# Table entries written a chunk later, the last chunk's choices at once, the slots directly behind the norm

### What does this kernel compute?

```python
x = x + attn(layernorm(x))            # 2 x 2048 tokens of 512
n = layernorm(x)
probs = softmax(n @ gate_w.T)         # 8 experts
w, ids = top_k(probs, 2); w = w / w.sum(-1)
routed = sum over the two experts of w * (silu(n @ w_gate[e]) * (n @ w_up[e])) @ w_down[e]
shared = (silu(n @ sw_gate) * (n @ sw_up)) @ sw_down
return x + routed + shared
```

### What does the change do?

The eight table writes of chunk c are issued by GpSimd one step later, behind the normalisation of chunk c+2 instead of ahead of it; for this, slots and entries have room for every chunk, and the token numbers are made once. The second weight is made ahead of the deviation. VectorE works out the slots directly behind the norm. In the last step logits are turned between the two halves of the first hidden product, the choices and the counts follow at once, the slots come ahead of the block map, and the second hidden slice comes behind. The rows of the second block are gathered in the expert stage. The identity matrix is made once, in the attention stage.

```diff
@@ -1084,9 +1084,9 @@
         euler, gap, ex = al.sb("c_euler", [P, TPC]), al.sb("c_gap", [P, TPC]), al.sb("c_ex", [P, TPC])
         den = al.sb("c_den", [P, TPC])
         place, placed = al.sb("c_place", [P, TPC, E]), al.sb("c_placed", [P, 2, TPC, E])
-        slotf, slot = al.sb("c_slotf", [P, 2, TPC]), al.sb("c_slot", [P, 2, TPC], U32)
-        tok = al.sb("c_tok", [P, TPC])
-        entry = al.sb("c_entry", [P, 2, TPC, 3], U32)
+        slotf, slot = al.sb("c_slotf", [P, 2, TPC]), al.sb("c_slot", [P, NCH, 2, TPC], U32)
+        tok = al.sb("c_tok", [P, NT])
+        entry = al.sb("c_entry", [P, NCH, 2, TPC, 3], U32)
         pads = al.sb("c_pads", [P, RUN, 3], U32)
         starts = al.sb("c_starts", [P, E, T // SLOTS])
         blk, blk_row = al.sb("c_blk", [P, NB, E]), al.sb("c_blk_row", [P, NB])
@@ -1145,7 +1145,7 @@
         s_sc = al.sem("c_entries_stored")
         s_map = al.sem("c_blocks_mapped")
 
-        NRC = 14
+        NRC = 16
 
         with nc.Block() as block:
             @block.sync
@@ -1198,10 +1198,9 @@
 
             @block.gpsimd
             def _(g):
-                make_identity(g, ident, s_cst, 0)
                 g.memset(mhalf[:], -0.5).then_inc(s_cst, 1)
 
-                def before_norm(c, first=False):
+                def normalize(c, first=False):
                     if not first:
                         g.wait_ge(s_o, c * 80)
                     g.tensor_tensor(on[:], oin[:], rin[:], ALU.mult).then_inc(s_on, 1)
@@ -1210,6 +1209,8 @@
                     for t in range(TPC):
                         ins = g.tensor_tensor(xw[:, t], xin[:, t], wob[:], ALU.add)
                     ins.then_inc(s_xw, 1)
+
+                def deviation(c):
                     wait_apart(g, s_var, c * TPC + TPC, s_gpass)
                     g.tensor_scalar(vare[:], mv[:, :, 1], EPS, None, ALU.add).then_inc(s_vare, 1)
                     g.wait_ge(s_vare, c + 1)
@@ -1229,39 +1230,48 @@
                         g.iota(starts[:], [[0, E], [SLOTS, T // SLOTS]], base=0, channel_multiplier=0, **kw).then_inc(s_rc, 1)
                         g.iota(blk[:], [[1, NB], [0, E]], base=0, channel_multiplier=0, **kw).then_inc(s_rc, 1)
                         g.iota(blk_row[:], [[SLOTS, NB]], base=0, channel_multiplier=0, **kw).then_inc(s_rc, 1)
-                        g.iota(tok[:], [[P, TPC]], base=0, channel_multiplier=1, **kw).then_inc(s_rc, 1)
+                        g.iota(tok[:], [[P, NT]], base=0, channel_multiplier=1, **kw).then_inc(s_rc, 1)
                         g.wait_ge(s_rc, 12)
                         g.affine_select(out=above[:], in_=above[:], compare_op=ALU.is_gt, fill=0.0, base=0,
                                         pattern=[[1, P]], channel_multiplier=-1).then_inc(s_rc, 1)
                         g.memset(pads[:, :, 1], T).then_inc(s_rc, 1)
-
-                def place_entries(c):
+                        for n in range(2):
+                            g.tensor_copy(entry[:, :, n, :, 0:2],
+                                          tok[:].rearrange("p (c t) -> p c t", c=NCH).unsqueeze(3).to_broadcast([P, NCH, TPC, 2])).then_inc(s_rc, 1)
+
+                def second_weight(c):
                     g.wait_ge(s_gap, c + 1)
                     if c:
                         g.wait_ge(s_slot, c)
                     g.tensor_tensor(ex[:], euler[:], gap[:], ALU.pow).then_inc(s_ex, 1)
+
+                def place_entries(c):
                     g.wait_ge(s_slot, c + 1)
                     if c == 0:
                         g.wait_ge(s_pad, 16)
                     for n in range(2):
                         for t in range(TPC):
-                            at = bass.IndirectOffsetOnAxis(ap=slot[:, n, t:t + 1], axis=0)
-                            g.indirect_dma_start(out=scratch["table"], in_=entry[:, n, t, :], out_offset=at,
+                            at = bass.IndirectOffsetOnAxis(ap=slot[:, c, n, t:t + 1], axis=0)
+                            g.indirect_dma_start(out=scratch["table"], in_=entry[:, c, n, t, :], out_offset=at,
                                                  in_offset=None).then_inc(s_sc, 16)
 
-                g.wait_ge(s_cst, 3)
-                before_norm(0, first=True)
+                g.wait_ge(s_cst, 1)
+                normalize(0, first=True)
+                deviation(0)
                 route_constants()
                 for c in range(NCH):
                     if c + 1 < NCH:
-                        before_norm(c + 1)
-                    place_entries(c)
+                        normalize(c + 1)
+                    if c:
+                        place_entries(c - 1)
+                    second_weight(c)
+                    if c + 1 < NCH:
+                        deviation(c + 1)
+                place_entries(NCH - 1)
                 g.wait_ge(s_xst, NCH * 16)
                 g.wait_ge(s_ol, NCH)
-                g.wait_ge(s_x1, NCH * TPC)
-                for b in range(2):
-                    g.wait_ge(keep["entries_in"][b], 16)
-                    gather_rows(g, keep, scratch["xn"], b, keep["x"][b], keep["x_in"][b])
+                g.wait_ge(keep["entries_in"][0], 16)
+                gather_rows(g, keep, scratch["xn"], 0, keep["x"][0], keep["x_in"][0])
 
             @block.scalar
             def _(act):
@@ -1427,15 +1437,11 @@
                     then(v.tensor_tensor(place[:], lb[:, POS:POS + TPC * E].rearrange("p (t e) -> p t e", t=TPC), region[:], ALU.add))
                     then(v.tensor_tensor(placed[:], oh2[:], place[:].unsqueeze(1).to_broadcast(wide), ALU.mult))
                     then(v.tensor_reduce(slotf[:], placed[:], AX.X, ALU.add))
-                    if c:
-                        v.wait_ge(s_sc, c * 2 * TPC * 16)
-                        then(v.tensor_scalar(tok[:], tok[:], float(CH), None, ALU.add))
-                    then(v.tensor_copy(slot[:], slotf[:]))
-                    then(v.tensor_copy(entry[:, :, :, 0:2], tok[:].unsqueeze(1).unsqueeze(3).to_broadcast([P, 2, TPC, 2])))
+                    then(v.tensor_copy(slot[:, c], slotf[:]))
                     v.wait_ge(s_ex, c + 1)
                     then(v.tensor_scalar(den[:], ex[:], 1.0, None, ALU.add))
-                    then(v.reciprocal(entry[:, 0, :, 2].bitcast(F32), den[:]))
-                    v.tensor_tensor(entry[:, 1, :, 2].bitcast(F32), ex[:], entry[:, 0, :, 2].bitcast(F32), ALU.mult).then_inc(s_slot, 1)
+                    then(v.reciprocal(entry[:, c, 0, :, 2].bitcast(F32), den[:]))
+                    v.tensor_tensor(entry[:, c, 1, :, 2].bitcast(F32), ex[:], entry[:, c, 0, :, 2].bitcast(F32), ALU.mult).then_inc(s_slot, 1)
 
                 def map_blocks():
                     v.wait_ge(s_cnt, 1)
@@ -1456,23 +1462,23 @@
                 def step(c, first=False, last=False):
                     if last:
                         expert_rows(c)
-                    hidden(c, 0, first)
-                    if not last:
+                        token_rows(c)
+                        choose(c)
+                        hidden(c, 0)
+                        slots(c)
+                        map_blocks()
+                        hidden(c, 1)
+                    else:
+                        hidden(c, 0, first)
                         expert_rows(c)
                         o_low(c + 1)
                         hidden(c, 1, first)
-                    token_rows(c, first)
-                    choose(c)
-                    if last:
-                        hidden(c, 1, first)
-                        map_blocks()
-                        slots(c)
-                    else:
+                        token_rows(c, first)
+                        choose(c)
                         residual(c + 1)
                         norm(c + 1)
+                        slots(c)
                     hidden(c, NF - 1, first)
-                    if not last:
-                        slots(c)
                     for half in (range(0, 2), range(2, 4)):
                         if not last:
                             x_low(c + 1, half)
@@ -1531,10 +1537,11 @@
                     pe.matmul(out, all_ones[:], sooner[c % 2][:].rearrange("p t e -> p (t e)"), start=False, stop=True).then_inc(s_pos, 1)
 
                 def counts():
+                    pe.wait_ge(s_both, NCH)
                     pe.matmul(lb[:, CNT:CNT + E], all_ones[:], sooner[NCH % 2][:, 0], start=True, stop=True).then_inc(s_cnt, 1)
 
-                def hidden(c, f, first=False):
-                    for which in range(2):
+                def hidden(c, f, first=False, both=range(2)):
+                    for which in both:
                         n = 2 * f + which
                         if n >= 5:
                             pe.wait_ge(s_sg, c * NF + (n - 5) // 2 + 1)
@@ -1553,7 +1560,6 @@
                         if slices[-1] == NF - 1:
                             ins.then_inc(s_dn, 1)
 
-                pe.wait_ge(s_cst, 3)
                 pe.wait_ge(s_wl, 1)
```

(30 more changed lines are left out.)

### Where does the old version spend its time?

One profiled execution on the slowest core, in us unless ns is written; L12 is line 12 of the kernel. 1 busy time (PEld: TensorE's weight loads), 2 busy tenths in 40 slices (PEclk: granted clock), 3 DMA queues, 4 the chain that ended last, 5 costly groups with the idle time before them and its releaser, 6 DMA issues. The chain is left out here.

```text
span 2532.1 us, 33323 instructions
## 1 busy us (share of the span) xinstructions
PE 2301.3 (91%) x11973; PEld 1450.3 (57%) x11973; DVE 1515.1 (60%) x3317; ACT 1042.6 (41%) x1925; POOL 1189.4 (47%) x765
## 2 busy tenths in 40 slices
PE   5998499999999999999999959999959999999997
PEld 5776244444444444444444336776747878788786
DVE  2665587677767677776767345555535555555553
ACT  2333045555555555555555632122113343333332
POOL 0000036566665656566565764344343544444543
PEclk8999599999999999999999979999979999999999
DMA  3766711313123131513121023343236656566561
GB/s 104 264 234 237 169 34 35 84 34 84 35 51 84 35 87 37 141 40 84 39 51 53 24 70 113 110 140 100 84 117 196 200 185 205 176 191 216 178 161 34
DMA packets 171610, 285.98 MB, mean 113 GB/s; under 512 B 30137, under 2 KB 72633, under 8 KB 171456
## 3 DMA queue, kind: packets, MB, share of 16 engines
q1 hardware_dynamic: 145152, 210.45, 28.5%
q0 software_dynamic: 26304, 73.54, 9.7%
HBM read 198.61 MB, written 92.38 MB: 115 GB/s over the span
## 5 line engine op out<-in xcount | busy, mean ns | idle before, releaser
L848 ACT ACTIVATE b_pt<-b_st 128x512 f32<-128x512 f32 (+3 forms) x1280 | 612.6, 535 | 485.5 <-DVE b_st L810 205.6
L665 POOL TENSOR_TENSOR b_acc<-b_acc,b_pt 128x1024 f32<-128x1024 f32 (+1 forms) x256 | 592.8, 2345 | 213.3 <-ACT b_pt L848 213.1
L789 DVE TENSOR_REDUCE b_mpart<-b_mx 128x1 f32<-128x512 f32 x768 | 512.3, 686 | 199.2 <-PE b_mx L905 196.7
L926 PE MATMUL b_st<-b_q,b_k 97*128 97x512 f32 (+2 forms) x1280 | 496.6, 401 | 74.8 <-ACT b_pt L848 54.6
L905 PE MATMUL b_mx<-b_k,b_q 96*128 96x512 f32 (+2 forms) x1280 | 508.1, 412 | 29.9 <-DVE b_mt L797 25.9
L905 PEld LDWEIGHTS b_mx<-b_k,b_q 96*128 96x128 f32 x1280 | 248.1, 195 | 284.4 <-DVE b_mpart L789 153.2
L926 PEld LDWEIGHTS b_st<-b_q,b_k 97*128 97x128 f32 x1280 | 241.8, 190 | 281.2 <-ACT b_pt L848 240.0
L939 PE MATMUL b_ob<-b_pt,b_v 128*32 128x512 f32 (+3 forms) x2560 | 302.2, 544 | 1.1 <-ACT b_pt L848 1.1
L786 DVE CUSTOM_DVE_ANT_0 b_unread<-b_mx,b_later 128x384 bf16<-128x384 f32 (+3 forms) x512 | 245.0, 485 | 89.2 <-PE b_mx L905 88.8
L665 POOL TENSOR_TENSOR b_acc<-b_pt 128x1024 f32<-128x1024 f32 x48 | 113.4, 2379 | 299.7 <-ACT b_pt L848 299.5
L69 PE MATMUL e_fb<-e_xh,e_w_guh 128*128 128x512 f32 (+1 forms) x552 | 220.4, 399 | 1.5 <-DVE e_xl L1744 1.5
(11 more groups left out here) (228 smaller groups left out, 3529.9 us busy)
## 6 DMA issues: line engine op xcount, KB each, us to landing
b_q<-scr_qh SPq DMA_DIRECT2D x64, 256.0 KB, 4.6
b_k<-scr_kh SPq DMA_DIRECT2D x64, 256.0 KB, 4.1
sw_gu<-in_L_ffn_w_gate_dram SPq DMA_DIRECT2D x12, 704.0 KB
sw_gu<-in_L_ffn_w_up_dram SPq DMA_DIRECT2D x12, 704.0 KB
a_xin<-in_L_attn_x_dram POOLq DMA_DIRECT2D x8, 1024.0 KB, 5.9
scr_qh<-a_qh SPq DMA_DIRECT2D x8, 1024.0 KB, 4.5
scr_ql<-a_ql SPq DMA_DIRECT2D x8, 1024.0 KB, 6.8
scr_kh<-a_kh SPq DMA_DIRECT2D x8, 1024.0 KB, 5.2
```

What stands on the lines that cost most here:

```text
L665: g.tensor_tensor(out[:, :, lo:], so_far[:, :, lo:], pt[n % NPB][:, :, lo:], ALU.add).then_inc(s_add, 1)
L789: v.tensor_reduce(part, mxb[i % NMX][:, 0:w], AX.X, ALU.max).then_inc(s_red, 1)
L848: act.activation(pt[n % NPB][:, j, lo:], stb[:, (2 * n + j) % NST, lo:], ACT.Exp, scale=SCALE).then_inc(s_exp, 1)
L926: pe.matmul(stb[:, (2 * n + j) % NST, lo:], kb[:, h, at:at + P], qb[:, h, q * CH + lo:(q + 1) * CH], start=True, stop=True).then_inc(s_st, 1)
```

### How fast was the old version?

| what | value |
|---|---|
| median of 3 runs | 2531.21 us (2529.5 to 2539.34) |
| profiled execution | 2533.65 us, its span 2532.1 us |
| TensorE (PE) busy | 2301.3 us, 91% |
| VectorE (DVE) busy | 1515.1 us, 60% |
| GpSimd (POOL) busy | 1189.4 us, 47% |
| ScalarE (ACT) busy | 1042.6 us, 41% |
| granted TensorE clock, mean | 0.96 |
| PE idle between the shared and the expert stage | 26.0 us in one piece |

### Did it help?

Run time went down by 1.1%.

The changed kernel takes 2507.47 us (median of 4, 2505.39 to 2513.75) against 2533.38 us (median of 4) for the kernel before: ratio 0.9889, 95% interval 0.9868 to 0.991, 22.8 to 33.4 us off. Its profiled execution, 2513.75 us with a span of 2512.2 us, is the slowest of its four.

What follows compares the result with a forecast made beforehand. TensorE was taken as the bound, standing still in the shared stage and at the border to the expert stage. Terms of 14 us, 12 us and perhaps 0.5 us were summed to 26 us off 2531: 2505 us, range 2493 to 2519.

Steps and rivals of the forecast that it cites:

- 14 us in the chunks: Shared stage: six chunks each save 3.6 us of stall and slow stretch, less 1.2 us given back, 2.4 us each.
- 12 us at the border: Border to the expert stage: earlier writes and moved gathers take off 14 us, less 2 us for the last store.
- Stall of 2.24 us in six chunks: Shared stage: TensorE's attention product waits about 2.24 us per chunk because GpSimd multiplies late, behind eight table writes; expected to go.
- A slow stretch of 1.4 us of the lower clock in each chunk: After each stall, seven TensorE matmuls lose about 0.2 us each, 1.4 us per chunk; expected to go.
- 1.2 us given back at the residual: In each chunk, TensorE comes sooner and meets VectorE's choice standing ahead of the residual, losing 1.2 us.
- The last chunk's writes, forecast 9 us sooner: End of the shared stage: earlier choices and slots let GpSimd's table writes start about 9 us sooner.
- the four gathers, forecast at 5 us: Border to the expert stage: moving four GpSimd row gathers of 1.25 us behind it takes off 5 us more.
- The 2 us taken off for the store of the last results: Border: the last store of results, held up by TensorE's new wait for the choices, may end the stage; costs 2 us.
- 0.5 us at the first border: First border: making the identities once gives perhaps 0.5 us.
- The way to the other side: Late writes delay GpSimd's second weight and deviation; norm and slots slip 3 us in seven chunks, about 2540 us; slower: 0.04.

### Why was the prediction right?

The forecast was 2505 us, 26 us less, from two places: 14 us in the chunks, 12 us at the border to the expert stage. Measured were 2507.47 us, 25.9 us less. Both places were the right ones. That the sum agrees to 0.1 us is luck: several terms were off and made up for each other, and executions of one kernel lie up to some 10 us apart.

**The cause of the outcome.** Two things. In the chunks it is mainly the slots (VectorE's places in the table), worked out directly behind the norm: the table writes start and end 5 to 6 us sooner, so GpSimd's multiplication and what follows it are ready before TensorE asks. With the writes put back at their old place and the slots early, six of the eight steps of the shared stage took 258.5 us, against 268.2 us with writes and slots both at their old places and 270.9 us in the kernel before; the last 2.7 us come from the other edits and from one slow stretch fewer. At the border it is the last chunk's choices and slots made early, and four gathers moved behind it: with the old order of the last step alone the way to the experts was 6.5 us longer, with the gathers back alone 5.9 us, together 12.4 us; the kernel with both of these, but with slots and writes at their old places, took 12.7 us less there than the kernel before. In the profiled execution of the changed kernel itself the two gave 7.65 and 13.58 us; the chunks gave less than they could because of the collision below.

**Stall of 2.24 us in six chunks, led back to GpSimd's late multiplication: right.** All six waits went, and came back at 2.1 us when slots and writes were both put back. What I named as the remedy was not what did it, though. "With the writes a chunk later the multiplication can start when its inputs land" is true, and it was not what was needed: with the writes at their old place no wait came back, and with the writes late but the slots at theirs the kernel took 2541.94 us, 34 us more than the changed one.

**A slow stretch of 1.4 us of the lower clock in each chunk: too high, in size and in number.** A step with one had 1.1 us more TensorE busy time than one without (42.97 against 41.83 us), but was only 0.7 us longer (45.8 against 45.1 us), as the wait for the residual fell away in it. And only four of the six stalls had one, three of them in the five inner steps. I had read one chunk and multiplied by six.

**1.2 us given back at the residual: right in size.** The wait is now 1.1 us in each chunk. Where no slow stretch had come before, 0.5 us of it had been there already, so only 0.6 us were given back. The inner steps fell from 45.5 us on average to 43.07 us where nothing else stood in the way, 2.4 us each. That is the forecast number (3.6 less 1.2 us), but from other parts: 2.24 us of stall, 0.4 us of slow stretches on average and 0.4 us of other edits that the forecast had not counted, less 0.6 us.

**What was left out: the collision.** The early multiplication meets VectorE's subtraction for the last hidden slice. In the profiled execution this cost four of the seven steps 1.2 us each, so the six steps gained 7.65 us, not the 12.3 us that the kernels without the collision and with early slots show. With the multiplication held back until that subtraction is done, they were 4.6 us shorter. How many chunks it strikes varies, none in two other kernels with the same order on GpSimd, and the total of the one with the wait, 2511.79 us, does not stand out of a scatter of some 10 us.

**12 us at the border: right, for another reason in one term.** The last chunk's writes, forecast 9 us sooner, were 8.65 us sooner than with the old order of the last step, of which 6.5 us reached the experts; the four gathers, forecast at 5 us, gave 5.9 us. The 2 us taken off for the store of the last results weren't due to it: the store landed at 1866.0 us, the last gathered rows at 1869.9 us, and the stage closed 6 us behind GpSimd's last gather before and after. About that much was lost on the way from the last write to the load of the entries, 6.2 us instead of 2.9 us in the kernel before and 3.8 us with the last step in its old order. The first expert's weights were moving at that time; that they are the cause was not tried.

**0.5 us at the first border, from making the identity once: not shown.** The wait there fell from 13.7 to 13.1 us, but two altered kernels with the same start showed 12.0 us, so it scatters by more than the term.

**The way to the other side**, the writes holding up second weight and deviation, did not come: GpSimd stood idle 4.9 to 7.4 us ahead of each second weight of the inner chunks, waiting for its input. What could undo the whole gain was a way I had not named: the late writes together with the old place of the slots, at a ratio of 1.0019 to the kernel before (1.0002 to 1.0036).

### What carries over to other kernels?

When a queue is late, look for what starts it before moving what it does: here the producer's few steps, moved ahead of a slice that nobody was waiting for, were enough, and moving the consumer added only a new neighbour. An operation that is freed from its queue starts when its data land, beside whatever stands there; look in the timeline which instructions of VectorE with two inputs in SBUF will be its neighbours. And read every repetition of a stall before multiplying one by the count.

### What did the runs show of the hardware?

VectorE and GpSimd blocked each other for whole instructions here, and which of them started first decided who waited. Where GpSimd's multiplication of 4.6 us had begun, VectorE's subtraction of two SBUF tensors took 4.94 to 5.08 us instead of 0.69 us, and a 128x64 product 4.42 to 4.66 us instead of 0.23 us. Where VectorE was first, by 0.01 to 0.4 us, it took its 0.69 us, and GpSimd's took up to 5.16 us. A cast and a tensor-scalar step of 8 and 4 columns, with one SBUF input each, took 1.07 and 1.18 us instead of 0.17 us beside GpSimd's additions of 1.3 us each. VectorE's subtraction with one input in PSUM (`c_xl`) took its usual 1.29 us for two in the midst of such a multiplication (from 1694.70 us, the multiplication 1690.79 to 1695.57 us):

```profile
1690.79 4.78 POOL L1206 TENSOR_TENSOR oin<-oin,rin 128x2048 f32<-128x2048 f32 x1 [5.07 <-DMA rin<-scr_rsum]
...
1694.70 1.29 DVE L1361 TENSOR_TENSOR c_xl<-c_ab,c_xh 128x512 fp32r<-128x512 f32 x2 [3.60 <-ACT c_xh L1299]
```

The Trainium skill says the same on its page "SBUF — State Buffer", section "Who interferes with whom": a VectorE instruction with two SBUF inputs contends with a GpSimd instruction that reads SBUF, one with at most one SBUF input (outside the two-port modes) does not, and the first to issue keeps the port for the whole instruction. The trace agrees on all three, with the numbers above. The page also counts casts and `tensor_scalar` among the instructions that can enter a two-port mode and then contend; the 1.07 and 1.18 us agree with that, though no run here shows the mode.

TensorE's clock fell to the lower of its two levels (matmuls of 0.63 us instead of 0.40 us) for 6 to 8 matmuls behind four of the six 2.24 us stalls of the kernel before and not behind the other two: the granted clock of a step was 0.96 with such a stretch and 1.00 without. Behind the 1.1 us waits of the changed kernel it fell in no step.
